# A fused attention kernel on eight cores: row sums and tile outputs one tick later, and the rotation of a query block cut into four parts

### What is the reference?

```python
def _L0_attn_ref(x, Wq, Wk, Wv, Wo):
    q = (x @ Wq).reshape(b, s, NHQ, HEAD_DIM).transpose(0, 2, 1, 3)
    k = (x @ Wk).reshape(b, s, NHKV, HEAD_DIM).transpose(0, 2, 1, 3)
    v = (x @ Wv).reshape(b, s, NHKV, HEAD_DIM).transpose(0, 2, 1, 3)
    q = _rope(q, THETA)        # concatenate([x1*cos - x2*sin, x2*cos + x1*sin])
    k = _rope(k, THETA)
    ...
    scores = jnp.einsum('bkgqd,bkmd->bkgqm', qg, k) / np.sqrt(HEAD_DIM)
    scores = jnp.where(causal, scores, -jnp.inf)
    attn = jax.nn.softmax(scores, axis=-1)
    out = jnp.einsum('bkgqm,bkmd->bkgqd', attn, v)
    ...
    return out @ Wo

x = x + _L0_attn_ref(_layernorm(x, axis=-1), L0_attn_Wq, L0_attn_Wk, L0_attn_Wv, L0_attn_Wo)
x = x + _L0_ffn_ref(_layernorm(x, axis=-1), L0_ffn_A, L0_ffn_B, L0_ffn_Wr)
```

### What does the change do?

Row sums and output of every tile except the second come one tick later than before: row sums four ticks after the last step and the output six, where it was three and five; a stage has 142 ticks where it had 141. The rotation becomes four parts. For the first 15 Q units of stages 1 to 7, each part follows one of the first four ticks of the next unit (where each tick has its addition first); for stage 0, the last Q unit of a stage and the K units it stays whole.

```diff
-ONES_AT = {ENDS[tp] + 3: tp for tp in range(NT)}
-OUT_AT = {ENDS[tp] + 5: tp for tp in range(NT)}
-NTICK = NSTEP + 5
+LATER = [0 if tp == 1 else 1 for tp in range(NT)]
+ONES_AT = {ENDS[tp] + 3 + LATER[tp]: tp for tp in range(NT)}
+OUT_AT = {ENDS[tp] + 5 + LATER[tp]: tp for tp in range(NT)}
+NTICK = NSTEP + 6
...
-        def rope(n):
+        def rope_cos(n):
...
-            nc.vector.tensor_tensor(tb[0][:, :], p, cost[:, c0:c0 + 512], OP.mult).then_inc(s_rr, 1)
-            nc.vector.tensor_tensor(tb[1][0:64, :], p[64:128, :], sint[64:128, c0:c0 + 512],
+            nc.vector.tensor_tensor(tb[0][:, :], pbank[n % 2], cost[:, c0:c0 + 512],
                                     OP.mult).then_inc(s_rr, 1)
-            nc.vector.tensor_tensor(tb[1][64:128, :], p[0:64, :], sint[0:64, c0:c0 + 512],
-                                    OP.mult).then_inc(s_rr, 1)
+
+        def rope_sin(n, lo, hi):
+            c0 = UNITS[n][3] * 512
+            nc.vector.tensor_tensor(tb[1][lo:lo + 64, :], pbank[n % 2][hi:hi + 64, :],
+                                    sint[hi:hi + 64, c0:c0 + 512], OP.mult).then_inc(s_rr, 1)
+
+        def rope_add(n):
...
             nc.vector.tensor_tensor(dst, tb[0][:, :], tb[1][:, :], OP.add).then_inc(s_rope, 1)
+
+        def rope(n):
+            rope_cos(n)
+            rope_sin(n, 0, 64)
+            rope_sin(n, 64, 0)
+            rope_add(n)
+
+        def rope_part(n, part):
+            if part == 0:
+                rope_cos(n)
+            elif part == 1:
+                rope_sin(n, 0, 64)
+            elif part == 2:
+                rope_sin(n, 64, 0)
+            elif part == 3:
+                rope_add(n)
...
             for s in range(a, b):
                 tick(k, s)
-            if UNITS[n][1] != "V":
+                if n % 24:
+                    rope_part(n - 1, s - a)
+            if UNITS[n][1] != "V" and (n < 24 or n % 24 >= 15):
                 rope(n)
```

More of the change, by code:

```diff
@@ L726, in evac_xnT @@
             nc.vector.tensor_copy(xnT_place(n, q), heads4(lnbank[q])).then_inc(s_evd, 1)
-        def rope(n):
+        def rope_cos(n):
             k, c, hh, g = UNITS[n]
             no = ROPE_NO[UNITS[n]]
-            p = pbank[n % 2]
             c0 = g * 512
@@ L742, in rope @@
                 e.wait_ge(s_vtp, 4 * k if k else 4)
-            nc.vector.tensor_tensor(tb[0][:, :], p, cost[:, c0:c0 + 512], OP.mult).then_inc(s_rr, 1)
-            nc.vector.tensor_tensor(tb[1][0:64, :], p[64:128, :], sint[64:128, c0:c0 + 512],
+            nc.vector.tensor_tensor(tb[0][:, :], pbank[n % 2], cost[:, c0:c0 + 512],
                                     OP.mult).then_inc(s_rr, 1)
-            nc.vector.tensor_tensor(tb[1][64:128, :], p[0:64, :], sint[0:64, c0:c0 + 512],
-                                    OP.mult).then_inc(s_rr, 1)
+        def rope_sin(n, lo, hi):
[3 more added lines that the diff above has]
+        def rope_add(n):
+            k, c, hh, g = UNITS[n]
+            no = ROPE_NO[UNITS[n]]
+            c0 = g * 512
             if c == "K":
```

### Where does the old version spend its time?

How to read it: one execution, slowest core, us unless ns; L and a number is a source line. 1 busy time by engine, 2 the same in 40 slices (tenths; PEclk the granted TensorE clock), 3 DMA queues, 4 the chain that set the end, 5 groups by cost and what they waited for, 6 DMA issues and landing times.

```text
span 2993.8 us, 45182 instructions; the slowest of 8 cores (2983.8 to 2993.8 us)
## 1 busy us (share of the span) xinstructions
PE 2838.8 (95%) x13296; PEld 1301.9 (43%) x13556; DVE 1553.2 (52%) x2537; ACT 1204.0 (40%) x1662; POOL 328.7 (11%) x450
## 2 busy tenths in 40 slices
PE   4699999999999999999999999999999999999995
PEld 2444444444444444444444444444444444444442
DVE  6823773675576476477377377355524214223314
ACT  5710662662663564465366266255510001001000
POOL 0000011011111101111110000001111111111110
PEclk9899999999999999999999999999999999999997
DMA  9622245545535535454642221543358647746754
GB/s 282 225 39 43 40 64 66 69 61 68 66 52 64 70 55 64 64 71 60 68 62 34 44 37 28 142 156 140 141 183 282 225 183 257 256 177 209 254 186 149
DMA packets 110467, 354.36 MB, mean 118 GB/s; under 512 B 12568, under 2 KB 12568, under 8 KB 91160
## 3 DMA queue, kind: packets, MB, share of 16 engines
q1 hardware_dynamic: 63864, 266.45, 25.9%
q0 software_dynamic: 46368, 85.00, 24.5%
HBM read 388.14 MB, written 81.79 MB: 157 GB/s over the span
## 4 chain that ended last, share of the span: by engine, by line
PE 85%; DVE 6%; DMA 4%; issue 3%; ACT 2%; DVEq 0%; SPq 0%; ACTq 0%; POOLq 0%
PE bank L488 40%; PE bank L517 28%; PE bank L337 7%; PE bank L353 7%; DMA xs<-x 2%; PE bank L361 1%; PE bank L423 1%; DVE esum L783 1%; ACT e L600 1%; DMA wo<-wos 1%; DVE bst L714 1%; DVE t L746 1%; DVE t L744 1%; DVE t L743 1%; PE bank L324 0%
## 5 line engine op out<-in xcount | busy, mean ns | idle before, releaser
L488 PE MATMUL bank<-xnT,wb 128*128 128x512 bf16 x6047 | 1497.3, 381 | 17.2 <-ACT xnT L572 7.7
L600 ACT ACTIVATE e<-bank,small 128x512 bf16<-128x512 f32 x1088 | 841.4, 776 | 563.4 <-PE bank L337 412.1
L488 PEld LDWEIGHTS bank<-xnT,wb 128*128 128x128 bf16 x6144 | 600.6, 98 | 707.2 <-issue 18.0
L517 PE MATMUL bank<-aoT,wo 128*128 128x512 bf16 x3502 | 832.8, 379 | 5.0 <-DMA wo<-wos 0.6
L783 DVE TENSOR_TENSOR esum<-esum,e 128x512 fp32r<-128x512 f32 x840 | 580.6, 691 | 267.1 <-ACT e L600 213.3
L517 PEld LDWEIGHTS bank<-aoT,wo 128*128 128x128 bf16 x3584 | 348.7, 98 | 419.2 <-issue 8.4
L337 PE MATMUL bank<-q,kt 128*128 128x512 bf16 x1088 | 413.5, 380 | 3.9 <-DVE q L759 2.3
L353 PE MATMUL bank<-e,vt 128*128 128x512 bf16 x1012 | 385.4, 381 | 1.9 <-DVE q L791 1.9
L627 ACT ACTIVATE sq<-d 128x512 f32<-128x512 bf16 x124 | 77.8, 627 | 651.5 <-DVE d L830 651.5
L804 DVE TENSOR_TENSOR h<-bank,h 128x512 f32<-128x512 f32 x128 | 88.0, 687 | 397.5 <-PE bank L517 396.7
L1065 POOL DMA_DIRECT2D wb<-wqkv x192 | 102.2, 532 | 1733.9 <-PE bank L488 1491.5
(11 more groups left out here) (85 smaller groups left out, 1115.2 us busy)
## 6 DMA issues: line engine op xcount, KB each, us to landing
wo<-wos SPq DMA_DIRECT2D x128, 1024.0 KB, 6.1
wb<-wqkv POOLq DMA_DIRECT2D x192, 256.0 KB, 7.4
wos<-wo POOLq DMA_DIRECT2D x128, 256.0 KB, 11.8
h<-xt SPq DMA_DIRECT2D x128, 256.0 KB, 6.3
out<-h SPq DMA_DIRECT2D x128, 256.0 KB, 9.6
xs<-x SPq DMA_DIRECT2D x15, 2048.0 KB, 19.2
aod<-q SPq DMA_DIRECT2D x28, 512.0 KB, 3.2
aoT<-aod SPq DMA_DIRECT2D x4, 3584.0 KB, 18.3
```

The source lines that it names most:

```text
L488: m = nc.tensor.matmul(heads4(pbank[n % 2]), wblk[blk_slot(b)][:, (ci % 8) * 128:(ci % 8 + 1) * 128], xchunk(g, ci), start=(ci == 0), stop ...
L517: m = nc.tensor.matmul(pbank[u % 2], wob[u % NW][:, ci * 128:(ci + 1) * 128], src, start=(ci == 0), stop=(ci == NCH - 1))
L600: nc.scalar.activation(ering[step % 4][:, :], sbank[step % 2], AF.Exp, bias=cvals[:, 3:4], scale=cvals[:, 2:3]).then_inc(s_ex, 1)
```

### How fast was the old version?

| | |
|---|---|
| timed runs, median (lowest to highest) | 3166.33 us (2994.51 to 3461.92) |
| profiled execution, its time | 2995.35 us |
| its span on the slowest core | 2993.8 us |
| TensorE matmul busy | 2838.8 us, 95% |
| VectorE busy | 1553.2 us, 52% |
| ScalarE busy | 1204.0 us, 40% |
| mean granted TensorE clock, eight cores | 0.983 to 0.990 of full speed |
| score, value and row-sum matmuls (lines 337, 353, 361) | 1088, 1012 and 128 in the records |

### What happened to the run time?

Change in run time: -1.1%.

The changed kernel takes 2961.66 us (median of its runs), 0.9886 of the kernel before, with a 95% interval of 0.9872 to 0.9900: about 34 us of 2994 us less. The profiled execution took 2961.14 us, its span is 2959.6 us. (The median of 3166.33 us that stands ahead as the time before holds runs in which one die ran at a lower clock; the ratio is taken from undisturbed runs alone, which for the kernel before lie at 2992 to 2995 us.)

The account below looks back on a forecast made before the run. The prediction took TensorE to bound the kernel in the attention stages. From 2995 us it subtracted 25 us of row-sum waits, net of some lag coming back, giving 2970 us, within 2955 to 2990 us.

Parts of the forecast that it names:

- What bounds it: Attention stages: TensorE bounds the kernel, busy 193.65 of 200 us, so at most near 55 us can be won.
- The link from the block to the wait: Attention stages: VectorE's unbroken 2.7 us rotation piles up additions, so row sums wait, 1.22 us on average.
- the 25 us: Row sums in the attention stages: most waits for VectorE's last addition go, 25 of 35.5 us won.
- The part that was to come back at the exponentials and the scores: Where tiles are short, VectorE's lag holds exponentials and scores instead, so some of the gain returns; no separate size given.
- The way to a slower kernel: 105 split rotations keep VectorE over the tick for four ticks, TensorE paying 0.4 us each time at scores: 42 us more.

### Why the kernel became faster, and where the prediction was off

The main cause: in the kernel before, TensorE stopped four times in each of seven stages because a tile's row sum came up while VectorE was still behind by the block of a rotation (2.7 us, often with an output of 0.7 us behind it), so that the last addition to the sum was not done. These 28 stops were 35.3 us of idle TensorE, all but 0.2 us of its waits at row sums for additions. Afterwards they are gone, and the attention stages take 1612.6 us instead of 1649.9 us on core 0. Each half of the change removes them by itself: with the row sums and outputs a tick later alone no row sum waits for an addition, and with the rotation in four parts alone 2.0 us of such waits are left.

**What bounds it: right.** The prediction read TensorE as the bound, with at most some 55 us of idle time to win, and named the row sum's wait for VectorE's last addition as nearly all of it. TensorE's busy time in 200 us rose from 193.65 to 199.43 us.

**The link from the block to the wait: right, and shown by making the block longer.** Lengthening the block by one reduction of 0.685 us in the kernel before made each of the four waits of a stage 0.60 us longer (1.12 to 1.72 us, for instance) and the kernel 1.0115 of before. In the changed kernel the same reduction left no wait of a row sum for an addition.

**The size: too low; the term that failed is the 25 us.** The prediction counted 25 of the 35.5 us as won, let the rest come back where VectorE's lag would hold the exponentials and the scores, and came to 2970 us; the kernel is about 34 us faster, at 2961.66 us. The attention stages alone became 37.3 us shorter on core 0, 37.5 us on core 6 (1650.1 us to 1612.6 us). The mechanism held; this term was sized too low, and for three reasons the sum was off:

- The part that was to come back at the exponentials and the scores didn't: TensorE's waits for exponentials at the scores are 0.5 us after the change (0.4 us before). Something came back elsewhere that the prediction hadn't named: once a stage a row sum waits 0.29 us for the bank and the value product behind it up to 0.28 us.
- A stop was counted at its idle time alone. The first matmul after a stop can't overlap the one before it. Without a stop the value product behind a row sum starts 0.45 us after the score ahead of it, with a stop of 1.44 us it starts 2.13 us after it (1010.99 to 1013.12), which is 0.24 us more than the idle time; at the 18 other stops where the records show all three matmuls at full clock it is 0.23 to 0.32 us, so 5 us for the 21 longer stops, and up to 7 us if the short fourth stop of each stage, which follows no score, costs the same. And after some stops of about 2 us the clock fell: in stage 1 of the kernel before, after a wait of 2.05 us, four matmuls took 1.91 us where 1.03 us is the rule. One such fall costs 1.7 us, and the kernel before had one or two on each of the cores looked at.
- A cost was left out on the other side. The last attention stage runs with two output banks instead of three, and there a value product waits for the output two tiles back, which now comes a tick later: 1.9 us of such waits before, 4.3 us after, and 0.8 to 1.3 us at an output product that wasn't there. The stretch of the output products grew from 1007.0 us to 1010.2 us on core 0; with the rotation in parts but the old ticks it stayed at 1007.0 us, and with the later ticks alone it was 1013.2 us.

The rows for this, kernel before, core 6: a row sum without a stop, then one with a stop.

```profile
1004.45 0.38 PE L337 MATMUL bank<-q,kt 128*128 128x512 bf16 x1
1004.48 0.58 PE L361 MATMUL bank<-esum,onesr 128*128 128x512 f32 x1
1004.90 0.39 PE L353 MATMUL bank<-e,vt 128*128 128x512 bf16 x1
...
1010.99 0.38 PE L337 MATMUL bank<-q,kt 128*128 128x512 bf16 x1
1012.80 0.47 PE L361 MATMUL bank<-esum,onesr 128*128 128x512 f32 x1 [1.44 <-DVE esum L779]
1013.12 0.39 PE L353 MATMUL bank<-e,vt 128*128 128x512 bf16 x1
```

The estimates add up. On core 6, the slowest core of both profiled executions, 35.3 us of waits, 5 to 7 us behind them and one fall of 1.7 us are gone, 42 to 44 us; the small waits of the changed kernel cost 0.97 us a stage (1.42 us instead of 0.45 us from score to value product at 1000.95), 6.8 us. That leaves 35 to 37 us, and 37.5 us were measured. The output products give 2.4 us back on this core, its first score came 2.5 us later, and what follows the last output product was 1.6 us shorter: 34.2 us in all. The start has nothing to do with the change, as far as is known: the first score lies between 282.9 and 292.7 us in all the traces, with and without it.

**What the prediction didn't see: either half was enough.** It named the later tick and the cut block side by side and took most of the wait as gone, not all. With the later ticks alone the kernel took 0.9891 of the time before (0.9862 to 0.9920), with the rotation in parts alone 0.9858 (0.9789 to 0.9926), with both 0.9886. The attention stages took 1611.9, 1613.2 and 1612.6 us on core 0. A stop needs both a block ahead and a row sum without slack behind it. The later tick gives 1.1 to 1.4 us; at the longest stop of a stage, about 2.1 us, it is enough only because the output of the tile before moved behind the last addition (0.6 us) and the rotation began 0.6 us earlier. Cutting the block leaves 2.0 us of 35.5 us. A second half on top of the first adds nothing to the time; whether it adds slack was not tried.

**The way to a slower kernel: not taken.** Four ticks of addition plus a part of the rotation against ticks of 1.1 to 1.3 us were to stop TensorE by 0.4 us at each of 105 split rotations. With the parts alone TensorE waits 0.4 us for exponentials at the scores in all. VectorE falls behind a little over the four ticks and catches up in the others of the unit: in one unit of the changed kernel (1084 to 1092 us, core 6) additions start 0.16, 0.53, 0.17 and 0.75 us after their exponentials end, an exponential waits 0.52 us for one of them, no score waits, and at 1091.44 us VectorE is idle again, waiting for an exponential.

The Trainium skill (Perfetto Trace Analysis, section Identifying the Most-Contended Engine) says that TensorE's busy share is no good measure of how near it is to its peak, because instructions are pipelined. A trace here agrees, for a second reason: in the kernel before with the longer block TensorE is busy for 88% of both of two stretches with 52 matmuls each (13.20 of 15.00 us, 11.38 of 13.00 us), though between the same two stops the first took 1.7 us longer because its clock had fallen. What was to be won by the change was read from the list of waits, not from the busy shares of 95% before and 96% after.

Open: whether parts alone, without the later ticks, is the fastest of the three. Its output stretch is 3 us shorter on core 0, and its profiled execution took 2954.61 us beside 2961.14 us, but the intervals of the ratios overlap. It also stays open what decides, among equal stops, which one the fall of the clock follows: in the kernel before, a wait of 2.05 us on core 6 in stage 1 brought one, and 2.06 us in stage 2 and the longest, 2.41 us in stage 4, did not.

### What carries over to other kernels?

Where one engine bounds the kernel, list its waits one by one by time and see whether they repeat at the same places of the loop; then ask what stood ahead of the engine that it waited for. A consumer without slack and a long block ahead of its producer make a stop only together, so either more slack or a shorter block removes it, and the cheaper of the two will do. Count for a stop its idle time, the overlap that it breaks, and the clock that may fall behind it.

### What did the runs show of the hardware?

- A stop costs more than its idle time. In rows at full clock, matmuls of 512 columns last 0.38 us each and start 0.215 us apart, so they overlap; a stop breaks the overlap. At a row sum that stopped TensorE the matmul behind it came 0.24 us later than the idle time accounts for (0.45 us without a stop, 2.13 us with one of 1.44 us).
- The granted clock can fall after a stop that is short beside the work around it. With the longer block, after TensorE had stood idle for 1.94 us, its matmuls lasted 0.63 us instead of 0.38 us, at 1.2 GHz instead of 2.4 GHz, for some 4 us, which cost 1.7 us; the granted clock over 15 us there was 0.89. Other stops of the same length brought no fall. The Trainium skill (TensorE: Matmul & The Clock Gate, the part on the HAM clock gate) gives the same two levels, 1.2 and 2.4 GHz, and 215.7 ns from start to start for 512 columns at the upper one; the trace agrees, with 0.215 us.
- An instruction of 0.685 us at the head of VectorE's block lengthened the waits behind it by 0.60 us, not by its own length. The rows of VectorE overlap at their ends there: the added instruction starts at 1200.08 us and lasts 0.68 us, the next starts at 1200.67 us, 0.59 us later (core 1 of the kernel before with the longer block).
